# The last eleven blocks of nodes of two graph layers summed by edge from gathered rows

## What was changed

In layers two and three only the first 38 blocks (`DENSE`) are summed with the dense matrix, without the identity matmul: DVE adds the sum to h in `mid`. The destinations of the other 11 blocks (1,386 nodes, about 45,700 edges) are summed from the last 94 chunks (`NCH`, the chunks that they need and four more). `third_norm` now also stores h by rows in DRAM. POOL gathers the rows of a chunk's sources with four indirect DMAs of 128 rows, up to eight chunks ahead; DVE builds four 128 x 32 matrices of weights; PE sums the chunk in four matmuls of 32 moving columns, spread evenly between the dense matmuls; DVE adds the 32 columns to `sparse_sum`, which begins as h. After all chunks PE takes eleven products from `sparse_sum`. The chunks' edge weights are loaded once. The diff, without the assertions, the flag's further conditions and the general branches:

```diff
+    DENSE = HI - HI * 11 // 49
+    SPARSE_FROM = DENSE * P
+    NCH = -(-E * (N - SPARSE_FROM) // (N * CHUNK)) + 4
+    FIRST_CH = CH - NCH
+    SUM_FROM = SPARSE_FROM - BLK
+    NSUM = N + WIN - SUM_FROM
+    RING = 8
...
+        sparse_rows = cut(0, RING, J, P)
+        sparse_weight = cut(0, NCH, J, of=scratch)
+        sparse_mark = cut(NCH * J, 2, J, WIN, of=scratch)
+        sparse_sum = cut(NCH * J + 2 * J * WIN, NSUM, of=scratch)
+        sparse_in = [sem(f"sparse_in{k}") for k in range(RING)]
+        weight_in, h_stored = sem("weight_in"), sem("h_stored")
+        H_STORES = NWIDE + (N % WIDE > P and N % P > 0)
+        WEIGHT_LOADS = 1 + (LAST >= J) + (LAST % J > 0)
...
         def loads_before(layer, k):

-            return (layer - 1) * len(range(k, HI, PLACES))
-
-        def aggregate_block(b, source, first, end):
+            return (layer - 1) * len(range(k, DENSE, PLACES))
+
+        def aggregate_block(b, source, first, end, last):


...
-                                           start=(i == 0), stop=False)
+                                           start=(i == 0), stop=(i == last))
...
+
+                def add_self(dve, b):
+
+                    dve.wait_ge(agg_done, b + 1)
+                    here = mid[:, nodes_of(b)]
+                    nc.vector.tensor_tensor(here, here, agg_bank[b % 2][:, 0:count_of(b)], ALU.add).then_inc(agg_saved, 1)
+
+                def chunks_in(b):
+
+                    return [c for c in range(NCH) if spot(c) // HI == b]
+
+                def spot(c):
+
+                    return ((c + 1) * DENSE * HI - 1) // NCH
+
+                def mark_chunk(dve, c):
+
+                    after(dve, summed, c - 1)
+                    here = sparse_mark[:, c % 2]
+                    nc.vector.tensor_tensor(here, bcast(iota_win, 1, J), bcast(dst_rel[:, FIRST_CH + c, :], 2, WIN),
+                                            ALU.is_equal).then_inc(hot, 1)
+                    dve.wait_ge(hot, c + 1)
+                    nc.vector.tensor_tensor(here, here, bcast(sparse_weight[:, c, :], 2, WIN), ALU.mult).then_inc(marked, 1)
+
+                def add_chunk(dve, c):
+
+                    base = load_base(FIRST_CH + c, SUM_FROM)
+                    dve.wait_ge(summed, c + 1)
+                    after(dve, added, c)
+                    here = sparse_sum[:, bass.ds(base - SUM_FROM, WIN)]
+                    nc.vector.tensor_tensor(here, here, bank[c % 4][:, 0:WIN], ALU.add).then_inc(added, 1)
+
+                def sum_chunk(pe, c):
+
+                    k = c % RING
+                    pe.wait_ge(sparse_in[k], LAND * ((layer - 1) * len(range(k, NCH, RING)) + c // RING + 1))
+                    pe.wait_ge(marked, c + 1)
+                    after(pe, added, c - 3)
+                    for j in range(J):
+                        ins = nc.tensor.matmul(bank[c % 4][:, 0:WIN], sparse_rows[:, k, j, :], sparse_mark[:, c % 2, j, :],
+                                               start=(j == 0), stop=(j == J - 1))
+                    ins.then_inc(summed, 1)
+
+                def sparse_product(pe, b):
+
+                    pe.wait_ge(added, NCH)
+                    after(pe, saved, b - 1)
+                    n = count_of(b)
+                    nc.tensor.matmul(product_bank[b % 2][:, 0:n], w0[:, layer, :],
+                                     sparse_sum[:, b * P - SUM_FROM:b * P - SUM_FROM + n], start=True, stop=True
+                                     ).then_inc(product, 1)
...
-                                for b in range(PLACES, HI):
+                                for b in range(PLACES, DENSE):
                                     sp.wait_ge(agg_done, b - PLACES + 1)
                                     load_place(sp, layer, b)
...
                             else:
-                                pool.sem_inc(gen_clear, 1)
+                                pool.wait_ge(h_stored, 16 * H_STORES * layer)
+                                for c in range(NCH):
+                                    after(pool, summed, c - RING + 1)
+                                    gather_chunk(pool, idx_all[:, FIRST_CH + c, :], sparse_rows[:, c % RING],
+                                                 sparse_in[c % RING], h_rows, P)
...
+                                nc.vector.memset(sparse_weight[:, :, :], 0.0)
...
-                                for b in range(HI):
+                                nc.vector.memset(sparse_sum[:, N - SUM_FROM:], 0.0)
+                                dve.wait_ge(weight_in, 16 * WEIGHT_LOADS)
+                                dve.wait_ge(sum_set, 1)
+                                mark_chunk(dve, 0)
+                                mark_chunk(dve, 1)
+                                for b in range(DENSE):
+                                    for c in chunks_in(b):
+                                        add_chunk(dve, c)
+                                        if c + 2 < NCH:
+                                            mark_chunk(dve, c + 2)
+                                    add_self(dve, b)
+                                    if b >= 2:
+                                        stats_of(dve, b - 2)
+                                for b in range(DENSE - 2, HI):
                                     stats_of(dve, b)
...
                             else:
-                                for b in range(HI + 1):
-                                    if b < HI:
+                                for b in range(DENSE + 1):
+                                    if b < DENSE:
                                         k = b % PLACES
                                         pe.wait_ge(place_in[k], 16 * (loads_before(layer, k) + b // PLACES + 1))
                                         after(pe, agg_saved, b - 1)
-                                        aggregate_block(b, place[k], 0, HI + 1).then_inc(agg_done, 1)
+                                        at = 0
+                                        for c in chunks_in(b):
+                                            end = spot(c) % HI + 1
+                                            if end > at:
+                                                ins = aggregate_block(b, place[k], at, end, HI - 1)
+                                                at = end
+                                            if at == HI:
+                                                ins.then_inc(agg_done, 1)
+                                                at = HI + 1
+                                            sum_chunk(pe, c)
+                                        if at < HI:
+                                            aggregate_block(b, place[k], at, HI, HI - 1).then_inc(agg_done, 1)
                                     if b >= 1:
                                         first_product(pe, b - 1)
+                                for b in range(DENSE, HI):
+                                    sparse_product(pe, b)
...
                             else:
-                                for b in range(HI + 1):
-                                    if b < HI:
-                                        save_aggregate(act, b)
-                                    if b >= 1:
-                                        save_product(act, b - 1)
+                                nc.scalar.copy(sparse_sum[:, 0:N - SUM_FROM], mid[:, SUM_FROM:N]).then_inc(sum_set, 1)
+                                for b in range(HI):
+                                    save_product(act, b)
...
+
+        def load_weights(sp):
+
+            begin, full, part = (CH - 1) * CHUNK, LAST // J, LAST % J
+            sp.dma_start(sparse_weight[:, 0:NCH - 1, :], edge_weight[FIRST_CH * CHUNK:begin].rearrange(
+                "(c p j) -> p c j", p=P, j=J), allow_slow_non_contiguous=True).then_inc(weight_in, 16)
+            if full:
+                sp.dma_start(sparse_weight[0:full, NCH - 1, :], edge_weight[begin:begin + full * J].rearrange(
+                    "(p j) -> p j", j=J), allow_slow_non_contiguous=True).then_inc(weight_in, 16)
+            if part:
+                sp.dma_start(sparse_weight[full:full + 1, NCH - 1, 0:part], edge_weight[begin + full * J:E].rearrange(
+                    "(p j) -> p j", p=1), allow_slow_non_contiguous=True).then_inc(weight_in, 16)
...
                                 for b in range(PLACES):
                                     load_place(sp, layer + 1, b)
+                                if layer == 0:
+                                    load_weights(sp)
...
                 with nc.Block() as block:
+                    @block.sync
+                    def _(sp):
+                        for v in range(NWIDE):
+                            sp.wait_ge(kept, v + 1)
+                            first, (whole, part) = v * (WIDE // P), divmod(width_of(v), P)
+                            if whole:
+                                sp.dma_start(h_rows[first * P:(first + whole) * P, :].rearrange("(h p) d -> p h d", p=P),
```

(35 more changed lines are left out.)

## What the kernel has to compute

```python
for i in range(3):                                  # h: 6250 x 128, float32
    agg = segment_sum(h[src] * w[:, None], dst, num_segments=6250)
    x = relu(bn(( h + agg) @ W0s[i]))
    x = relu(bn(x @ W1s[i]))
    h = bn(x)
    if i != 2: h = relu(h)
x = layernorm(x_in + h)
x = layernorm(x + attention(x, edges))              # untouched by the change
```

## Where the time went without the edit

| what | value |
|---|---|
| median time, 3 runs | 4782.2 us (4773.49 to 4787.49) |
| time of the profiled execution | 4779.94 us |
| its span in the profile | 4777.2 us |
| busy in the whole span: PE, DVE, ACT, POOL | 84%, 58%, 41%, 36% |
| stretch 1900 to 2400 us, in layer three: PE busy | 500.00 us of 500.00 |
| the same stretch: DVE, ACT, POOL busy | 12.67, 21.00, 0.00 us |
| the same stretch: granted TensorE clock, DMA share, DMA rate | 1.00, 0.73, 284 GB/s |
| load of one place (3,136 KB), issue to landing, median | 10.5 us |

### Profiler output for the unedited kernel

The page is one execution under the profiler, slowest core; times in us unless marked ns, Lnnn a source line. Parts: engine busy times, 40 slices in busy tenths (PEclk is TensorE's granted clock), DMA queues, the critical chain, the costliest instruction groups (busy, mean ns, idle before and its releaser), DMA issues. The chain is left out here.

```text
span 4777.2 us, 99786 instructions
## 1 busy us (share of the span) xinstructions
PE 4004.4 (84%) x35615; PEld 3818.6 (80%) x35615; DVE 2754.6 (58%) x9695; ACT 1945.6 (41%) x5304; POOL 1739.8 (36%) x1743
## 2 busy tenths in 40 slices
PE   2999999999799997999956777777877777787876
PEld 2899999999699996999944777777777777777774
DVE  5899999998200003000054777777677777767676
ACT  3444444443200002000033666666566666656564
POOL 3210110110000000000002777777777777777770
PEclk6999999999899998999976888888788888878787
DMA  4333333433577774777713333333333333333321
GB/s 145 143 157 141 158 151 140 168 142 155 198 286 281 284 283 163 286 281 286 281 55 93 79 80 80 80 79 80 78 80 79 80 80 79 79 78 78 75 75 55
DMA packets 185529, 677.14 MB, mean 142 GB/s; under 512 B 49601, under 2 KB 133430, under 8 KB 166227
## 3 DMA queue, kind: packets, MB, share of 16 engines
q1 hardware_dynamic: 124978, 549.73, 30.2%
q0 software_dynamic: 55984, 120.52, 10.6%
q10 hardware_dynamic: 4080, 0.54, 0.1%
HBM read 503.56 MB, written 167.08 MB: 140 GB/s over the span
## 5 line engine op out<-in xcount | busy, mean ns | idle before, releaser
L609 POOL DMA_INDIRECT arena<-att_rows,idx_all x1612 | 1577.2, 978 | 576.4 <-issue 489.2
L658 PE MATMUL bank<-arena 128*128 128x128 f32 (+1 forms) x14406 | 1769.2, 278 | 4.7 <-PEq L580 4.7
L658 PEld LDWEIGHTS bank<-arena 128*128 128x128 f32 x14406 | 1671.8, 192 | 5.2 <-issue 5.2
L1710 PE MATMUL bank<-work,arena 128*128 128x128 f32 x3224 | 575.2, 333 | 451.6 <-DVE mid L1527 310.7
L1710 PEld LDWEIGHTS bank<-work,arena 128*128 128x128 f32 x3224 | 483.7, 229 | 481.7 <-ACT work L1620 443.9
L641 DVE BATCH_NORM_STATS2 stats<-mid 128x6 f32<-128x128 f32 (+1 forms) x147 | 42.5, 289 | 1111.2 <-ACT mid L700 1111.2
L953 ACT COPY arena<-bank 128x392 f32<-128x392 f32 x782 | 379.5, 486 | 634.2 <-PE bank L883 632.8
L883 PE MATMUL bank<-work 128*128 128x98 bf16 x9375 | 523.3, 208 | 95.9 <-DVE work L729 70.3
L883 PEld LDWEIGHTS bank<-work 128*128 128x128 bf16 x9375 | 477.5, 98 | 122.5 <-DVE work L729 87.5
L729 DVE TENSOR_TENSOR work<-work,scratch 128x1568 bf16<-128x1568 bf16 x588 | 536.3, 966 | 0.0
L1339 POOL MEMSET mid<- 128x6282 f32 x1 | 5.3, 5333 | 1423.2 <-POOLq L580 1423.2
(11 more groups left out here) (215 smaller groups left out, 5230.6 us busy)
## 6 DMA issues: line engine op xcount, KB each, us to landing
arena<-adjacency SPq DMA_DIRECT2D x98, 3136.0 KB, 10.5
adjacency<-arena SPq DMA_DIRECT2D x49, 3136.0 KB, 10.1
scratch<-in_edge_attr SPq DMA_DIRECT2D x402, 128.0 KB
arena<-att_rows,idx_all POOLq DMA_INDIRECT x1612
att_rows<-work SPq DMA_DIRECT2D x25, 128.9 KB
work<-in_x SPq DMA_DIRECT2D x25, 125.0 KB
x_rows<-work SPq DMA_DIRECT2D x25, 125.0 KB
work<-x_rows SPq DMA_DIRECT2D x25, 125.0 KB
```

The costliest lines, as they stand in the source:

```text
L609: pool.indirect_dma_start(out=out_rows[:, j, 0:width], out_offset=None, in_=table, in_offset=bass.IndirectOffsetOnAxis(ap=chunk_idx[:, j:j ...
L658: ins = nc.tensor.matmul(agg_bank[b % 2][:, 0:n], h_nodes[:, i, :], source[:, i, 0:n], start=(i == 0), stop=False)
L1710: ins = nc.tensor.matmul(bank[4 + d][:, 0:P], rows[:, u, j, 0:P], prob_turned[:, d, j * P:(j + 1) * P], start=(j == 0), stop=(j == J - 1))
```

## Expected

PE was taken to bound layers two and three: 430 us dense plus 56 sparse, about 486; late rows 5 and last products 6 made 497 for 558. Two layers gave 122, less 5 for preparations: 4665 us, range 4632 to 4712.

## Measured

The edit saved 0.88% of the run time.

The changed kernel takes 4744.3 us (median of 11 runs, 4715.19 to 4761.72); the kernel before, run beside it, 4784.67 us (11 runs, 4773.49 to 4825.22). The ratio is 0.9912, 95% interval 0.9888 to 0.9936: faster by about 40 us between the medians (42 by the ratio), a third of the 117 us that were forecast (122 in the layers, less 5).

A forecast was written before the change was run, and what follows sets the result against it.

The forecast's parts named there:

- 122 in the layers: Layers two and three: each about 497 us for 558, so the two layers give 122 us.
- 0.15 us for each sparse matmul: PE in layers two and three: price of a matmul with 32 moving columns, 56 us for 376.
- 497 forecast: Time of layer two or three after the change: about 497 us, for 558 before.
- The forecast's 430 us for the 38 dense blocks: PE in layers two and three: 38 remaining dense blocks at 11.11 + 0.2 us each, 430 us a layer.
- 5 us or so: Storing h, loading the weights in 16-byte pieces and longer phase ends may take back this much of the gain.
- that PE sets the pace there: Layers two and three: PE needs about 486 us a layer, POOL 470.
- the 125 and 9 us taken off PE: PE, each layer: 11 blocks removed (125 us) and the 38 other self matmuls removed (9 us).
- the gather's 1.25 us: POOL in layers two and three: an unblocked gather every 1.25 us, so 376 take 470 us.
- the late first rows: Layer start: the first chunk's rows, due in the first block, come late by about 5 us.
- the cost of the eleven last products: Layer end: eleven sparse products, each through PE and ACT, add some 6 us.
- that the DMA holds: Layers two and three: gathers add 24 MB to 122 MB a layer, and the DMA is expected to hold.
- The way to the other side: Gathers slow down beside place loads: at 1.6 us each, 602 us a layer, kernel about 4870 us; slower given 0.05.

## Looking back

### Why the prediction was right in its direction and wrong in its size

The kernel became faster by about 40 us (4784.67 to 4744.3 us, ratio 0.9912), as forecast in sign. The forecast was 4665 us, 117 us less than its base of 4782.2 us, in a range of 4632 to 4712.

The main cause of the small gain is that a sparse matmul costs PE as much as a dense one: it has to load 128 x 128 new weights, however few columns move. The forecast read two matmuls of eight moving columns that took 0.51 us in the attention, set a part aside for the latency of the last record, and estimated 0.15 us for each sparse matmul. That step failed. The trace after shows the eight weight loads of a chunk in 0.90 us, 0.11 us each, and the loads of the dense sum at the same 0.11 us: each float32 matmul has two loads, and 376 matmuls cost about 84 us a layer instead of 56. The row that was read allows this price as well, because too much of its 0.51 us was set aside as latency: four records (two matmuls) of this shape take 0.51 us and eight take 0.96 us, in the run with eight moving columns, so two more matmuls cost 0.45 us.

Three runs separate the causes. With 8 moving columns instead of 32 nothing changed (544.4 and 542.6 us from the third norm to the end of the aggregation, for 544.3 and 542.6). With weights of 32 columns instead of 128 the loads of a chunk fell from 0.90 to 0.37 us and the layers by 29 and 30 us; the other 20 us or so of the 50 that the loads saved were lost almost wholly to 0.20 us more before each chunk, whose cause is open. With half of the sparse matmuls the layers fell by 37.5 and 36.8 us.

The Trainium skill, "TensorE: Matmul & The Clock Gate", section "LDWEIGHTS (loading the stationary operand)", says that a load takes its number of columns over 1.2 in ns, whatever the rows; an estimate by that formula is 107 ns for 128 columns and 27 ns for 32. The trace agrees roughly for 128 columns, with 0.111 us from load to load. For 32 columns it differs, with 0.046 us (0.37 us over eight), and the measurement decides.

The sum of layer two, with the sizes of the trace after: 3,724 records of the dense sum and 72 of the products between them, at 0.1115 us, are 423 us; the sparse matmuls 85; the wait for the first gathered rows 4.4; the slow first forty records 2.6 (7.29 us for 4.71, at a granted clock of 0.66); and 9.7 us pass from the end of the last chunk to the next norm, 4.9 of them in the eleven sparse products. That is 525 us. From PE's first matmul to the next norm 526.8 and 525.6 us were measured in layers two and three, against 497 forecast. The forecast's 430 us for the 38 dense blocks were some 7 us too many: it took 11.11 us for the sum of a block, the last record's latency included, while its own figures, 558 less 125 and 9, make 424. This error and the 28 us a layer of the sparse matmuls work against each other. The kernel before took 565.7 and 560.0 us where the forecast had 558. The gain of the two aggregations was thus 38.9 and 34.4 us, 73 us for the 122 forecast.

The second miss was the price of the preparations, put at "5 us or so". The load of the edge weights in pieces of 16 bytes alone cost 18.2 us: SP issued it behind three place loads, was held for 27.5 us, and the phase could not end before (DVE stood idle for 18.36 us). With the load moved to the start of layer one, SP was past it in 7.9 us, layer one's stretch from its first norm to its second went back from 38.8 to 20.75 us, and the kernel took 4723.2 us. Between the third norm's start and PE's first matmul, where h is now stored by rows, 3.9 us were added in layer two and 3.5 us in layer three (13.6 to 17.5 us and 13.5 to 17.0 us). SP issued these stores until 2.1 us before PE's first matmul of layer two, which fits, but no run took the store by itself. Together that is 26 us for the 5 forecast. So the parts that the change touches gave about 48 us in the two profiles instead of 117: 49 us are missing in the aggregations and 21 in the preparations. The distance from these 48 us to the 40 us between the medians lies within the spread of the whole kernel (the ratio's interval is 31 to 54 us).

Right were: that PE sets the pace there (400.00 us busy of 400.00 before and after, at full clock); the 125 and 9 us taken off PE (2,156 dense records fewer, 22 blocks of 98); the gather's 1.25 us, so that POOL's 470 us stay below PE's time; the late first rows (4.4 and 4.7 us of waiting, for 5) and the cost of the eleven last products (4.9 us on PE, for 6 with what follows them); and that the DMA holds (share 0.78 for 0.73, and no wait of PE on a place). The way to the other side, gathers slowed by the place loads, did not occur: a gather took 0.945 us busy in these layers and 0.988 us in the attention.

The 13.9 us by which the untouched attention was longer in the change's profile are no part of the cause that could be shown: the kernel before took 2318.9 and 2335.7 us for that stretch in two profiles, and kernels with the change 2317.0 to 2339.4 us in six. An effect of a few us is not excluded by this.

### What to carry to other kernels

When dense work is replaced by many small matmuls, count the weight loads, not the moving columns: a float32 matmul with 128 x 128 new weights had a floor of 0.22 us here, and cutting its moving columns from 128 to 32 or 8 bought nothing. Take the price from the spacing of the loads in a long run of them, not from a short group with its latency guessed away. And ask of each new DMA which queue stands before it, and which phase's end waits for the engine that issues it.

### What the runs showed of the hardware that was not expected

Float32 matmuls with 8, 32 and 128 moving columns have the same spacing, two weight loads of 0.11 us, at full clock. SP can be held by a DMA of many small pieces: a load of 11,904 pieces of 16 bytes (93 chunks of 512 weights, four at a time) held it 27.5 us behind 9.6 MB of other loads and 7.9 us alone; the pieces moved behind the other loads, but what holds SP itself was not tested. And the gathers hardly felt the place loads beside them: 1.25 us from one to the next at a DMA share of 0.78, as in the attention at 0.31.
